# Expert stage: the next group's rows are turned after a group's first products instead of before them

### Which function is being tuned?

```python
probs = softmax(xf @ Wg); topv, topi = top_k(probs, 2)
gates = topv / sum(topv)
...                                   # rows of each expert gathered into expert_in, cap per expert
h = gelu(einsum('ecd,edh->ech', expert_in, W1) + b1)     # 256 -> 1024
y = einsum('ech,ehd->ecd', h, W2) + b2                   # 1024 -> 256
...                                   # y times gate, added to the row it came from
x = x + layernorm(that sum)
```

### What was edited?

In `splits` the two "T" entries of group q + 1 move from in front of the "H" entries of group q to behind them (and behind the two weight pieces). On TensorE the call that turns group q + 1 moves from in front of `hidden` of group q to behind it. The other engines follow `splits`, and the waits are the same calls as before. No instruction is added or taken away.

```diff
             if e2 == 1 and not more:
                 pieces = []
-            if q + 1 < NQ:
-                seq += [("T", q + 1, c) for c in range(CD)]
             for half in range(2):
                 seq += [("H", q, m) for m in range(4 * half, 4 * half + 4)]
                 seq += pieces[half:half + 1]
+            if q + 1 < NQ:
+                seq += [("T", q + 1, c) for c in range(CD)]
         return seq
...
                 def turn(i, seq, more):
                     turned(i, 0)
                     for q in range(NQ):
+                        hidden(i, q, seq)
                         if q + 1 < NQ:
                             turned(i, q + 1)
-                        hidden(i, q, seq)
                         if q > 0:
                             outer(i, q - 1, seq)
                     outer(i, NQ - 1, seq)
```

### What does the profiler show before the change?

The page is one execution under the profiler, slowest core; times in us unless marked ns, Lnnn a source line. Parts: engine busy times, 40 slices in busy tenths (PEclk is TensorE's granted clock), DMA queues, the critical chain, the costliest instruction groups (busy, mean ns, idle before and its releaser), DMA issues. The chain is left out here.

```text
span 4217.7 us, 74102 instructions
## 1 busy us (share of the span) xinstructions
PE 3914.6 (93%) x28420; PEld 2991.3 (71%) x28420; DVE 2685.9 (64%) x7775; ACT 2115.4 (50%) x3994; POOL 1161.4 (28%) x1097
## 2 busy tenths in 40 slices
PE   5999999999999899999999999999999699999992
PEld 2444444444445788888888888888888599999992
DVE  4788888888885566555565565555565555555555
ACT  1566666666665555554455554554454333333323
POOL 3233343343332311111112111121111133333334
PEclk8899999999998999999999999999999799999996
DMA  3543543444432100000000000000001133333336
GB/s 72 96 97 57 97 91 60 94 92 66 78 82 71 36 26 20 22 22 21 20 22 22 22 20 18 16 20 10 19 20 34 52 65 72 69 65 70 69 60 191
DMA packets 176466, 227.02 MB, mean 54 GB/s; under 512 B 27293, under 2 KB 152572, under 8 KB 176113
## 3 DMA queue, kind: packets, MB, share of 16 engines
q1 hardware_dynamic: 148080, 185.86, 19.2%
q0 software_dynamic: 26736, 31.70, 4.9%
q10 hardware_dynamic: 1296, 4.72, 0.3%
HBM read 90.63 MB, written 87.05 MB: 42 GB/s over the span
## 5 line engine op out<-in xcount | busy, mean ns | idle before, releaser
L861 ACT ACTIVATE probs<-a_scores 128x1024 f32<-128x1024 f32 (+3 forms) x768 | 615.0, 811 | 333.4 <-PE a_scores L757 327.7
L1014 DVE CUSTOM_DVE_ANT_0 a_scores<-a_scores,mask 128x384 f32<-128x384 f32 (+3 forms) x1024 | 480.3, 513 | 115.4 <-PE a_scores L743 109.7
L757 PEld LDWEIGHTS a_scores<-q_st,k_st 50*128 50x128 f32 x1536 | 147.2, 189 | 379.2 <-issue 242.8
L275 POOL TENSOR_TENSOR l_ln_rstd<-l_ln_ve,minus_half 128x4 f32<-128x4 f32 x80 | 81.9, 1023 | 1051.5 <-DVE l_ln_ve L248 1051.2
L1812 ACT ACTIVATE l_o<-l_num,l_den 128x64 f32<-128x64 f32 x960 | 222.1, 320 | 286.3 <-DVE l_den L2295 280.4
L1017 DVE TENSOR_REDUCE mx<-a_scores 128x2 f32<-128x1024 f32 x256 | 310.5, 1222 | 79.5 <-PE a_scores L743 78.3
L757 PE MATMUL a_scores<-q_st,k_st 50*128 50x512 f32 (+3 forms) x1536 | 345.3, 447 | 9.0 <-DVE mx L1014 4.3
L743 PE MATMUL a_scores<-k_st,q_st 48*128 48x512 f32 (+3 forms) x1536 | 303.9, 394 | 48.9 <-ACT probs L861 29.5
L777 PE MATMUL a_out<-probs,v_aug 128*32 128x512 f32 (+3 forms) x3072 | 344.2, 521 | 3.2 <-POOL probs L942 3.2
L942 POOL TENSOR_SCALAR_AFFINE_SELECT probs<-probs 128x512 f32<-128x512 f32 x256 | 164.7, 643 | 522.3 <-ACT probs L861 512.7
L2611 PE MATMUL e_out<-e_weights_hi,e_hT_hi 128*128 128x256 f32 x1088 | 303.9, 279 | 0.0
(11 more groups left out here) (266 smaller groups left out, 10388.8 us busy)
## 6 DMA issues: line engine op xcount, KB each, us to landing
q_st<-parts SPq DMA_DIRECT2D x192, 128.0 KB, 4.6
k_st<-parts SPq DMA_DIRECT2D x192, 128.0 KB, 6.5
expert_rows_scratch<-empty_row SPq DMA_DIRECT2D x34, 520.0 KB, 9.4
l_x<-x_scratch SPq DMA_DIRECT2D x32, 512.0 KB, 3.8
e_weights<-in_L_ffn_W_dram SPq DMA_DIRECT2D x16, 1024.0 KB, 7.0
e_rows<-expert_rows_scratch SPq DMA_DIRECT2D x24, 390.0 KB, 3.2
e_rows<-expert_rows_scratch SPq DMA_DIRECT2D x16, 520.0 KB, 3.9
x_in<-in_L_attn_x_dram SPq DMA_DIRECT2D x8, 1024.0 KB, 5.6
```

The lines of the kernel that those rows point to most:

```text
L757: last = nc.tensor.matmul(psum_r[:, R.slot(u), h2, 0:w], k_st[rows, 2 * hg + pair, i * P:(i + 1) * P], q_st[rows, 2 * hg + pair, q0:q0 + w ...
L861: nc.scalar.activation(probs[:, k % 3, 2 * pair:2 * pair + 2, 0:w], psum_r[:, R.slot(u), :, 0:w], ACT.Exp).then_inc(R.evacuated[R.slot(u)], 1)
L1014: last = nc.vector.tensor_tensor_reduce(s, s, mask[:, HALF - w:HALF], 1.0, LEAST, ALU.add, ALU.max, out[:, h2, :])
```

### How long did it take before?

| | before |
|---|---|
| median time, us | 4223.31 |
| profiled execution, us | 4219.47 |
| its span, us | 4217.7 |
| granted TensorE clock, mean | 0.968 |
| TensorE busy, whole span | 93% |
| stretch 3800 to 3900 us: TensorE / VectorE / ScalarE / GpSimd busy, us | 100.00 / 57.80 / 34.35 / 37.23 |
| the same stretch, granted clock | 1.00 |

### What happened to the run time?

The kernel now needs 0.57% more time.

The change makes the kernel slower: 4247.87 us against 4223.31 us, +24.6 us (medians of five runs each). The ratio is 1.0057, with a 95% interval of 1.004 to 1.0075, or 17 to 32 us. The sign was forecast; the size was not: the forecast was 4238 us, in a range of 4232 to 4246.

The account below looks back on a forecast made before the run. The prediction took TensorE as the expert stage's limit. Three turns of 4.5 - 0.4 us and one of 4.5 - 1.4 us summed to +15 us, giving 4238 us (slower by 0.36%), range 4232 to 4246.

Parts of the forecast that it names:

- The sign: Whole kernel: slower, by 0.36%; chances slower 0.84, within 0.2% 0.12, faster 0.04.
- A steady group gains and loses nothing: Steady groups of the expert stage: the earlier group's products still hide the split of the next rows; no TensorE gap to remove.
- group 0's first products start 0.4 us sooner: Head of each turn: group 0's first products need not wait for group 1's turn, so start about 0.4 us sooner.
- In the first turn 1.4 us was forecast: Head of the first turn: group 0's first products start 1.4 us sooner, at 3341.7 instead of 3343.15.
- 4.5 us between group 0's and group 1's first products, none covered: Head of each turn: group 1, turned after group 0's first products, waits for its split; 4.5 us including 0.1 us signal.
- The sum, three turns of 4.5 - 0.4 and one of 4.5 - 1.4, +15 us: Four turn heads: uncovered 4.5 us each, less earlier starts of 0.4 or 1.4 us; +15 us, giving 4238 us.
- The clock: New waits at the heads: TensorE's granted clock might fall there, a reason for times above the range of 4232 to 4246 us.
- The rival, not slower because GpSimd's scatter sets the end of a turn: End of a turn: GpSimd's scatter, not TensorE, sets it and swallows late products; near 4223 us; chance within 0.2%: 0.12.

### Why was the prediction right in sign and too small?

The main cause of the 24.6 us is the head of each of the four turns (a turn takes two experts through the stage, in groups of rows), where no second products cover the split of group 1's rows. There TensorE stands idle for 3.48 us, and the granted clock then falls to 0.50 for about 3.4 us of products, which makes them 1.53 us longer. With the new order only at the heads the stage of the experts was 22.6 us longer than before (820.5 against 797.9 us); with the new order everywhere but in group 0 it was 0.3 us longer (798.2 us), and the kernel took 4219.57 us, ratio 0.9996 [0.998, 1.0012].

- **A steady group gains and loses nothing: right.** TensorE was busy for the whole of 3800 to 3900 us before and after, and all that the stage lost outside the heads is 0.5 us. The turn of the next rows costs the same in front of the first products as behind them, as long as second products cover the split.
- **At the head, group 0's first products start 0.4 us sooner, as group 1 is no longer turned in front of them: right.** They start 2.72 instead of 3.08 us after their own rows' turn began, 0.36 us sooner, in the later turns. In the first turn 1.4 us was forecast, and the start came 4.85 - 3.42 = 1.43 us sooner.
- **4.5 us between group 0's and group 1's first products, none covered: right.** Measured 4.51 us, of which 0.10 us between the end of the split and the first product. It could be read beforehand since the kernel before ran the same chain of splits, for group 2, one place later.
- **The sum, three turns of 4.5 - 0.4 and one of 4.5 - 1.4, +15 us: the step that failed.** It took the matmuls behind a wait as long as they were before. The clock was named as a reason for the upper end of the range, and got no term in the sum. The rows show 1.53 us more in group 1's first products in each turn (12.81 against 11.28 us), 6.1 us in all, and 2.0 us more in the opening products of the first turn (13.82 against 11.82), which swallowed the 1.43 us of the earlier start. Not all of the 2.0 us is shown to be the change's: in the kernel whose waits were filled with spare matmuls, which has the same instructions up to there, they took 12.57 us, 0.75 more than before.
- **The rival, not slower because GpSimd's scatter sets the end of a turn: it did not hold.** The heads' loss arrives at the end of the stage in full: 24.2 us there, 24.6 us in the medians.

The sum, by the two timelines, from the start of a turn's first row turn to its first second product:

| | before | after | difference |
|---|---|---|---|
| first turn, us | 28.52 | 35.15 | +6.63 = -1.43 + 2.00 + 4.52 + 1.53, rounded |
| second turn, us | 26.21 | 31.90 | +5.69 = -0.36 + 4.51 + 1.53, rounded |

Both spans hold the turn of group 2's rows (0.57 us before, 0.58 after), so the 4.51 or 4.52 us count in full. The third and fourth turns have the same head, 2.71 us, and the same 4.51 us behind it, so the four give 6.63 + 3 x 5.69 = 23.7 us of the 24.2 us in the stage.

That the clock, and not late hidden rows, made the products slow is shown by filling the wait: with 14 spare matmuls in each wait, the wait for the split was as long (4.51 us) but the clock stayed at 1.00 and the products took 11.28 us; the stage shrank by 7.4 us, 6.1 of them in these products, and the kernel took 4236.37 us, ratio 1.0028 [1.0013, 1.0043] to the kernel before. What is left over the kernel before in the stage is 16.8 us: the waits less the earlier starts, 3 x 4.15 + 3.09 = 15.5 us, where the forecast's sum had 15, then 0.75 us of opening products and 0.5 us outside the heads.

The Trainium skill, page "TensorE: Matmul & The Clock Gate", Part 1, says that half rate is the array's default, also after idleness, and that activity lifts it. The traces agree in the main: the granted clock was 0.65 in the four microseconds behind a 3.48 us wait, and 1.00 there once the wait was filled; seven of eight such waits, in two kernels, were followed by slow products, and one was not.

### What carries over to other kernels?

Before moving a producer behind the work that hides it, look at the first pass of the loop: in the steady state the cover may come from the pass before, and the first pass of each turn has none. When a change opens a wait on TensorE, give its sum a second term for the matmuls behind the wait, at the spacing that the trace shows at half clock (here 0.43 against 0.23 us, 1.53 us behind seven waits of eight). Here such products made most of the step from 15 to 24 us. Where spare matmuls can fill the wait, they may be cheaper than the slow products: 56 of them made the stage 7.4 us shorter, 6.1 us of it by the clock. An earlier start that lands where the clock is still low may bring little or nothing: of 1.43 us, 0.7 us were left in one trace and none in another.

### What did the runs show of the hardware that was not expected?

The clock falls late. TensorE was already running again for about 1 us at full spacing before the matmuls slowed, at 3569.18 after a restart at 3568.17; the wait itself shows 1.00.

The same wait does not always cost it. With the new order at the heads alone, three of the four waits of 3.48 us were followed by products of 12.80 or 12.81 us, and the fourth by products of 11.27 us, from 3964.19 us on, with the clock at 1.00:

```profile
3960.00:3964.00 4.00, 0.71 (x7) 0.47 (x5) 3.63 (x7) 2.11 (x4) 0.00 (x0) 1.00 0.01 2
3964.00:3968.00 4.00, 3.81 (x17) 3.12 (x18) 1.02 (x6) 1.36 (x2) 0.00 (x0) 1.00 0.40 100
```

Waits of 1.13 us (before) and 1.68 us (after) at the heads of the later turns were not followed by a drop: the products behind them took 11.28 us in both kernels. The opening products of the first turn, which begin at half clock, took 13.82, 12.57 and 14.01 us in three kernels whose instructions up to there are the same (the changed one, the one with the waits filled, the one with the new order at the heads alone), so up to 1.4 us of the stage vary by themselves. With the old order at the head they took 11.82 and 11.79 us. The spacing reached 0.23 us between 6.2 and 6.4 us after the stage's first row turn in the two kernels with the old head and in the filled one, and 9.1 and 9.5 us after it in the other two; why is not shown.
